# A graph network's first and attention-add stages: broadcast in pieces, turned product, sums taken with the add

## The diff under test

The source broadcast leaves `setup`: ScalarE's queue issues it in five pieces in the first stage, and VectorE waits for a piece before the first group that reads it. The product there takes the weights as the stationary side and 500 columns of a whole group at a time, four products for a group into one PSUM tile of 4 x 32 rows, which is copied to SBUF and turned back by four transposes; statistics and scales run two groups ahead, and TensorE transposes the next group before and after a group's products. In `add_attention` the add also gives row sums (accum_out), ScalarE squares the sum about a centre and sums the squares, and bn_stats stays for group 0 alone, to give the centre; the row loads are issued ahead of the bias, and loops are unrolled. The feed-forward stage works out mean and variance from these sums.

```diff
@@ setup
-                      (T.y[:], A.y.rearrange("(p t) c -> p t c", t=TILES)),
-                      (T.srcq_i[:].rearrange("p t q -> p (t q)"), A.src_tiled.unsqueeze(0).to_broadcast([PARTS, E])))
+                      (T.y[:], A.y.rearrange("(p t) c -> p t c", t=TILES)))
@@ l0_node_messages
-    hT = sb("hT", [128, 2, KC, PARTS])
+    hT = sb("hT", [128, 2, KC, GROUP * PARTS])
+    mT = sb("mT", [4 * F, 2, GROUP * PARTS])
...
-            def messages(g, b):
+            def messages(g):
+                if g % 4 == 0:
+                    dve.wait_ge(srcs_in[g // 4], 16)
...
-                for j in range(GROUP):
-                    dve.wait_ge(psM_ready, 1)
...
-                    nc.vector.tensor_copy(stage[:, b, j], psM[j % 2][0:PARTS].rearrange("p a f -> p (a f)")).then_inc(done, 1)
+                dve.wait_ge(psM_ready, 1)
...
+                nc.vector.tensor_copy(mT[:, b], psM[b][:]).then_inc(done, 1)
...
+                nc.vector.tensor_copy(stage[:, b], psR[b][0:PARTS]).then_inc(done, 1)
...
             statistics(0)
...
+            statistics(1)
+            for g in range(GROUPS):
+                if g + 2 < GROUPS:
+                    statistics((g + 2) % 4)
+                messages(g)
...
         @block.scalar
         def _(act):
+            for n in range(GROUPS // 4):
+                tiles = slice(n * SPAN, (n + 1) * SPAN)
+                act.dma_start(T.srcq_i[:, tiles].rearrange("p t q -> p (t q)"),
+                              src_tiled[n * SPAN * PARTS:(n + 1) * SPAN * PARTS].unsqueeze(0).to_broadcast([PARTS, SPAN * PARTS]))\
+                    .then_inc(srcs_in[n], 16)
...
+            def products(b):
+                pe.wait_ge(hT_ready, GROUP)
...
+                for c in range(4):
+                    last = nc.tensor.matmul(psM[b][c * F:(c + 1) * F], W.in2f[:, min(c, 1)], hT[:, b, c], start=True, stop=True)
...
+            def rows(b):
...
+                for j in range(GROUP):
+                    last = nc.tensor.transpose(psR[b][0:PARTS, j], mT[:, b, j * PARTS:(j + 1) * PARTS], T.ident[:])
...
+            def step(n, more=True):
+                after = (n + 1) % 4
+                if more:
+                    transpose(after, 0)
+                    transpose(after, 1)
+                products(n % 2)
+                if more:
+                    transpose(after, 2)
+                    transpose(after, 3)
+                rows(n % 2)
...
-                        for c in range(4):
-                            last = nc.tensor.matmul(psM[j % 2][0:PARTS, c], hT[:, j % 2, c], W.in2f[:, min(c, 1)],
-                                                    start=True, stop=True)
@@ add_attention
+            for b in range(2):
+                rows_dma(sp, rows[:, b], agg_t[:, b * GROUP:(b + 1) * GROUP], rows_in[b])
             sp.dma_start(bias_col[:], bias).then_inc(chip.sem("bias_in"), 16)
-            sp.wait_ge(chip.sem("bias_in"), 16)
...
+                nc.vector.scalar_tensor_tensor(xT[:, m, cols(g)], psT[g % 2][m][:], bias_col[:, m:m + 1], xT[:, m, cols(g)],
+                                               ALU.add, ALU.add, accum_out=T.sums[:, m, g:g + 1]).then_inc(done, 1)
...
-                    for m in range(KC):
-                        nc.vector.bn_stats(out=T.bn_stats[:, m, ds(i * 2 + b, 1)].rearrange("p a s -> p (a s)"),
-                                           in_=xT[:, m, cols]).then_inc(done, 1)
+            for m in range(KC):
+                nc.vector.bn_stats(out=first[:, m], in_=xT[:, m, cols(0)]).then_inc(done, 1)
...
+                    nc.scalar.activation(squares[:, m % 2], xT[:, m, cols(g)], ACT.Square, bias=T.centre[:, m:m + 1],
+                                         accum_out=T.squares[:, m, g:g + 1]).then_inc(adone, 1)
@@ norm_feed_forward
-                for m in range(KC):
-                    nc.vector.bn_aggr(out=mv[:, m], in_=T.bn_stats[:, m]).then_inc(done, 1)
...
+                do(nc.vector.tensor_reduce(mean[:], T.sums[:], AXIS.X, ALU.add),
+                   nc.vector.tensor_reduce(scale[:], T.squares[:], AXIS.X, ALU.add))
...
```

More of the change, by code:

```diff
@@ L234, in layernorm_scales, with l0_node_messages @@
     nc.gpsimd.tensor_tensor(shift, shift, rstd, ALU.mult).then_inc(normed, 1)
-def l0_node_messages(chip, sb, ps, x, T, W):
+def l0_node_messages(chip, sb, ps, x, src_tiled, T, W):
     nc = chip.nc
@@ L244, in l0_node_messages @@
     stats = sb("stats", [PARTS, GROUP, 6])
-    mv = sb("mv", [PARTS, 2, GROUP, 2])
-    rstd, shift = sb("rstd", [PARTS, 2, GROUP]), sb("shift", [PARTS, 2, GROUP])
+    mv = sb("mv", [PARTS, 4, GROUP, 2])
+    rstd, shift = sb("rstd", [PARTS, 4, GROUP]), sb("shift", [PARTS, 4, GROUP])
     h = sb("h", [PARTS, 2, D])
-    hT = sb("hT", [128, 2, KC, PARTS])
+    hT = sb("hT", [128, 2, KC, GROUP * PARTS])
+    mT = sb("mT", [4 * F, 2, GROUP * PARTS])
     stage = sb("stage", [PARTS, 2, GROUP, MSG])
     psT = ps("psT", 2, [128, KC, PARTS])
-    psM = ps("psM", 2, [128, 4, F])
+    psM = ps("psM", 2, [4 * F, GROUP * PARTS])
+    psR = ps("psR_m", 2, [128, GROUP, MSG])
     loaded, x_free = ([chip.sem(f"{name}_{n}") for n in range(4)] for name in ("x_loaded", "x_free"))
@@ L256, in l0_node_messages @@
     hT_ready, hT_free, psM_ready, psM_free = (chip.sem(n) for n in ("hT_ready", "hT_free", "psM_ready", "psM_free"))
+    mT_ready, psR_ready, psR_free = (chip.sem(n) for n in ("mT_ready", "psR_ready", "psR_free"))
+    srcs_in = [chip.sem(f"srcs_in_{n}") for n in range(GROUPS // 4)]
+    SPAN = 4 * GROUP
     done, var_ready = chip.sem("dve_done"), chip.sem("var_ready")
@@ L311, in statistics @@
                 dve.sem_inc(loaded[n], -ROWS_DMA)
-                layernorm_stats(chip, dve, lambda j: xin[n][:, j], stats, mv[:, n % 2], var_ready)
-            def messages(g, b):
-                tiles = ds(g * GROUP, GROUP)
+                layernorm_stats(chip, dve, lambda j: xin[n][:, j], stats, mv[:, n], var_ready)
+            def messages(g):
+                b = g % 2
+                tiles = slice(g * GROUP, (g + 1) * GROUP)
+                if g % 4 == 0:
+                    dve.wait_ge(srcs_in[g // 4], 16)
+                    dve.sem_inc(srcs_in[g // 4], -16)
                 nc.vector.tensor_tensor(T.same_src[:, tiles], T.srcq_i[:, tiles], bcast(T.src_i[:, tiles], PARTS),
                                         ALU.is_equal).then_inc(chip.sem("same_src_made"), 1)
-                dve.wait_ge(stored[b], ROWS_DMA)
-                dve.sem_inc(stored[b], -ROWS_DMA)
-                for j in range(GROUP):
-                    dve.wait_ge(psM_ready, 1)
-                    dve.sem_inc(psM_ready, -1)
-                    dve.sem_inc(hT_free, 1)
-                    nc.vector.tensor_copy(stage[:, b, j], psM[j % 2][0:PARTS].rearrange("p a f -> p (a f)")).then_inc(done, 1)
[L326 to L329, removed]
+                dve.wait_ge(psM_ready, 1)
+                dve.sem_inc(psM_ready, -1)
+                dve.sem_inc(hT_free, 1)
+                nc.vector.tensor_copy(mT[:, b], psM[b][:]).then_inc(done, 1)
+                dve.wait_ge(done, 1)
+                dve.sem_inc(done, -1)
+                dve.sem_inc(psM_free, 1)
+                dve.sem_inc(mT_ready, 1)
                 dve.wait_ge(chip.sem("dups_marked"), 1)
@@ L332, in messages @@
                 nc.vector.tensor_reduce(T.dup[:, tiles], T.earlier[:, tiles], AXIS.X, ALU.add).then_inc(done, 1)
-                dve.wait_ge(done, 1)
-                dve.sem_inc(done, -1)
-            statistics(0)
[L337 to L344, removed]
+                dve.wait_ge(stored[b], ROWS_DMA)
+                dve.sem_inc(stored[b], -ROWS_DMA)
+                dve.wait_ge(psR_ready, 1)
+                dve.sem_inc(psR_ready, -1)
+                nc.vector.tensor_copy(stage[:, b], psR[b][0:PARTS]).then_inc(done, 1)
+                dve.wait_ge(done, 2)
+                dve.sem_inc(done, -2)
+                dve.sem_inc(psR_free, 1)
+                dve.sem_inc(stage_ready[b], 1)
+            dve.sem_inc(psR_free, 2)
+            statistics(0)
+            statistics(1)
[3 more added lines that the diff above has]
+                messages(g)
             dve.wait_ge(hT_free, 2)
@@ L348, in _ @@
             dve.sem_inc(psM_free, -2)
+            dve.wait_ge(psR_free, 2)
+            dve.sem_inc(psR_free, -2)
         @block.scalar
         def _(act):
+            for n in range(GROUPS // 4):
[3 more added lines that the diff above has]
+                    .then_inc(srcs_in[n], 16)
             with act.Fori(0, GROUPS // 4):
@@ L358, in relu @@
                     def relu(j):
-                        nc.scalar.activation(h[:, j % 2], xin[n][:, j], ACT.Relu, bias=shift[:, b, j:j + 1],
-                                             scale=rstd[:, b, j:j + 1]).then_inc(h_ready, 1)
+                        nc.scalar.activation(h[:, j % 2], xin[n][:, j], ACT.Relu, bias=shift[:, n, j:j + 1],
```

(170 more changed lines are left out.)

## The computation

```python
h = relu(layernorm(x))                               # 10000 x 512
hs = h[:, :128] @ w_in2f_s / sqrt(128)               # 10000 x 32
hv = einsum('nbc,bf->nfc', h[:, 128:].reshape(n, 128, 3), w_in2f_v) / sqrt(128)
s, v = hs[src], hv[src]                              # the messages' rows, gathered per edge
...                                                  # edge products, segment_sum by dst, nodes
for l in range(2):
    ...                                              # q, k, v, scores, softmax over the edges, agg
    attn = agg.reshape(n, 512) @ Wo[l].T + bo[l]
    x = batchnorm(x + attn, g1[l], beta1[l])         # mean and variance over the 10000 nodes
    ff = relu(x @ W1[l].T + b1[l]) @ W2[l].T + b2[l]
    x = batchnorm(x + ff, g2[l], beta2[l])
```

## Baseline

| what | value |
|---|---|
| time, median of 3 | 4272.48 us (4266.44 to 4273.11) |
| the profiled execution's own time | 4276.68 us |
| its span | 4274.9 us |
| TensorE matmul busy | 3037.6 us (71%) |
| VectorE busy | 2071.2 us (48%) |
| GpSimd busy | 1759.4 us (41%) |
| ScalarE busy | 1382.6 us (32%) |
| moved | 563.65 MB, mean 132 GB/s |

### Its profile

One profiled execution on the slowest core, in us unless ns is written; L12 is line 12 of the kernel. 1 busy time (PEld: TensorE's weight loads), 2 busy tenths in 40 slices (PEclk: granted clock), 3 DMA queues, 4 the chain that ended last, 5 costly groups with the idle time before them and its releaser, 6 DMA issues. The chain is left out here.

```text
span 4274.9 us, 59926 instructions
## 1 busy us (share of the span) xinstructions
PE 3037.6 (71%) x13010; PEld 2366.9 (55%) x13010; DVE 2071.2 (48%) x3710; ACT 1382.6 (32%) x1997; POOL 1759.4 (41%) x1485
## 2 busy tenths in 40 slices
PE   4973321555767989788499649798978849964933
PEld 3961211444556767666378545676766637854532
DVE  2542221654552222255566488442225565648877
ACT  2542320005763434333233102343433323310255
POOL 1336646371110024477378306001447737830621
PEclk9995555557778999899799859899989979985965
DMA  5754442006752222377344456222237744445567
GB/s 173 219 162 87 88 115 37 0 2 192 215 169 75 91 86 92 108 219 215 116 122 130 121 142 182 85 91 87 91 106 215 219 123 122 130 122 143 176 188 218
DMA packets 330470, 563.65 MB, mean 132 GB/s; under 512 B 166761, under 2 KB 178414, under 8 KB 312636
## 3 DMA queue, kind: packets, MB, share of 16 engines
q1 hardware_dynamic: 144338, 397.10, 30.8%
q0 software_dynamic: 186048, 165.69, 16.4%
HBM read 294.08 MB, written 282.70 MB: 135 GB/s over the span
## 5 line engine op out<-in xcount | busy, mean ns | idle before, releaser
L1624 PE MATMUL psP<-w_high,x_high 128*125 128x512 f32 x1920 | 777.9, 405 | 196.6 <-PEq L1620 195.4
L1624 PE MATMUL psP<-w_high,x_low 128*125 128x512 f32 x1920 | 765.8, 399 | 0.0
L1624 PE MATMUL psP<-w_low,x_high 128*125 128x512 f32 x1920 | 763.6, 398 | 0.0
L1576 DVE TENSOR_TENSOR x_low<-xT,x_high 128x1000 fp32r<-128x1000 f32 (+1 forms) x320 | 300.6, 940 | 735.8 <-DVEq L1574 735.8
L1624 PEld LDWEIGHTS psP<-w_high,x_high 128*125 128x125 f32 x1920 | 360.4, 188 | 342.3 <-issue 257.6
L1534 ACT ACTIVATE row<-psP 125x512 f32<-125x512 f32 x480 | 287.8, 600 | 802.8 <-ACTq L1533 802.8
L1568 POOL TENSOR_TENSOR row<-row,bias_row 125x512 f32<-125x512 f32 x160 | 206.5, 1291 | 783.7 <-POOLq L1567 783.7
L1624 PEld LDWEIGHTS psP<-w_high,x_low 128*125 128x125 f32 x1920 | 360.1, 188 | 93.2
L1624 PEld LDWEIGHTS psP<-w_low,x_high 128*125 128x125 f32 x1920 | 361.3, 188 | 85.5
L1524 ACT ACTIVATE x_high<-xT 128x1000 fp32r (+3 forms) x320 | 266.0, 833 | 165.2 <-ACTq L1519 137.8
L1816 POOL DMA_INDIRECT v_rows<-v,src_i x160 | 211.9, 1324 | 173.3 <-issue 163.5
(11 more groups left out here) (287 smaller groups left out, 5557.6 us busy)
## 6 DMA issues: line engine op xcount, KB each, us to landing
k<-row SPq DMA_DIRECT2D x160, 224.0 KB
q<-row SPq DMA_DIRECT2D x160, 224.0 KB
v<-row SPq DMA_DIRECT2D x160, 224.0 KB
attn_rows<-agg SPq DMA_DIRECT2D x40, 896.0 KB
x_rows<-x_rows SPq DMA_DIRECT2D x80, 448.0 KB
agg_l<-xT SPq DMA_DIRECT2D x40, 448.0 KB
agg<-xT SPq DMA_DIRECT2D x20, 896.0 KB
xin_d<-in_x SPq DMA_DIRECT2D x40, 448.0 KB
```

What stands on the lines that cost most here:

```text
L1576: nc.vector.tensor_tensor(x_low[:, b], xs, x_high[:, b], ALU.subtract).then_inc(s["split_ready"], 1)
L1624: last = nc.tensor.matmul(psP[k % 4][0:PARTS], x[:, b, c, j * PARTS:(j + 1) * PARTS], w[:, c], start=n == 0, stop=n == len(parts) - 1)
```

## Forecast, written ahead of the run

The prediction took TensorE to bound the first stage and VectorE to be busy 34.48 us in 40 in the attention add. Savings of 54 and 28 us, 82 us together, gave 4192 us, between 4168 and 4226, faster with 0.95.

## Timing with the edit

The edit saved 1.7% of the run time.

The changed kernel takes 4199.56 us (4194.85 to 4202.46) against 4269.81 us of the kernel before beside it: a ratio of 0.9834 (95% interval 0.9817 to 0.9851), 70 us less. The forecast of 4192 us was 7.6 us too low, and its range holds the time.

A forecast was written before the change was run, and what follows sets the result against it.

The forecast's parts named there:

- its 54 us for the first stage: Setup and first stage: 38 us of broadcast wait removed plus 16 us from the new product, 54 us saved.
- The setup wait: Setup, 10 to 48 us: no engine works until the source broadcast arrives; moved in pieces behind first loads, all 38 us go.
- the product's term: First stage: cheaper products free 2.6 us a group, 52 us in 20 groups, of which 16 us were counted.
- The price of the new product: First stage: four products of 500 columns at 0.85 us each make 3.4 us a group, against 7.0 us before.
- The forecast's reason for counting so little of this: First stage: only 16 of 52 us, as relu, copies and transposes alternate and 5 MB of broadcast join busy DMA engines.
- The first stage of before as one at full clock: First stage, unchanged kernel: bound by TensorE, 48.30 us busy in 50 at full clock.
- The attention add, forecast at 28 us: Attention add: without bn_stats the next load goes sooner; a group falls from 6.0 to about 5.3 us, two layers 28 us.
- the forecast's strongest case against itself: Both stages: adds and squares at twice their length, broadcast starving first-stage loads; each gives back its gain, 4290 us.
- The 225 GB/s as a possible ceiling of the DMA: First stage: if 225 GB/s is the ceiling, 51 MB need 227 us, the stage gives 38 us, about 4206 us in all.
- The forecast 82 us: Whole kernel: 54 us from setup and first stage plus 28 us from two attention adds, 82 us saved.

## Looking back

### Why the prediction was right, with two terms mis-sized against each other

The main cause of the 70 us are three separate gains, each measured by itself: the turned product with the statistics ahead 32 us, the attention add 29 us, the broadcast in pieces 12 us. They make 73 us, so the parts add up within the intervals of the runs. In the traces the first stage ended 14.7 us earlier with the broadcast alone, 34.9 us with the product alone, and 48.5 us with both. The forecast had 38 us for the first, 16 for the second and 28 for the attention add. That its 54 us for the first stage came near 48.5 us is luck: one term was 23 us too large and the other 19 us too small.

**The setup wait, forecast as 38 us and counted in full: mis-sized.** The wait did go, as setup ended at 11 instead of 48 us. But with the broadcast alone moved, the first stage ended only 14.7 us earlier and the time fell by 12 us. While the broadcast ran alone, the mean busy share of the 16 DMA engines was 0.31, which is 5 of 16. The forecast did not ask which engines these are, and counted what the broadcast would cost the stage under the product's term. What shared those five engines waited: with the broadcast alone moved, the first group's statistics came 14 us instead of 7 behind the loads' start, and two groups took 19.1 us instead of 10.3; in the changed kernel it was 16 us, and two groups of 15.4 and 16.8 us instead of 8.9. With each piece split into 112 and 13 partitions the broadcast was done by 54 us instead of 89, the long groups were gone, and the stage ended 15 us earlier than in the changed kernel. The first statistics still came 11 us behind the loads, so a part of the delay is not the narrow transfer's; what it is was not run. The Trainium skill ("DMA: Bandwidth & Descriptors", "Why a DMA increments its semaphore by 16 and not by 1") says that a transfer runs on the largest number of engines up to 16 that divides the slowest dimension of both its sides: 5 for 125 partitions, 16 for 112. The trace agrees, with 0.31 for the broadcast alone; split, its queue took 46.1% of the 16 engines' time between 11 and 27 us, more than five of them could give, where it had taken 19.9%.

**The product, forecast at 16 us out of 52 that TensorE would gain: mis-sized the other way.** Alone it made the first stage 35 us shorter. The pace of a group fell from 10.5 to 9.0 us, 25 us over 17 groups, and the last two groups, with no statistics and no next group to transpose, took 4.7 and 4.1 us instead of 10.3. The product and the earlier statistics were not run apart.

The price of the new product was wrong twice, and the errors met. The forecast took 0.85 us for a product of 500 columns from a row of 10 records; but a product leaves two records, so these were five products of 1.70 us on average, and four of them in a row would make 6.8 us and free nothing of the 7.0 us for a group. What it did not foresee is that four products into four bands of 32 PSUM partitions run together: they took 1.04 us where the granted clock was 1.00 and 1.90 us where it was 0.50, hardly more than a single product of 500 columns (1.02 and 1.87 us). The Trainium skill ("TensorEngine Tiling (Array Packing)", "Key Properties") says that different tiles of the array can run products in parallel; products into four bands of PSUM would be such a case, and the trace agrees with a factor of 3.9. So the products took 1.7 us a group on average and the transposes back 0.9, and TensorE was relieved of 4.4 us a group instead of the forecast's 2.6.

The forecast's reason for counting so little of this, relu, copies and transposes alternating, is not the first thing that sets the new pace but the next. VectorE waited 2.6 us in each group for GpSimd, which worked on the scales of a later group before the mask that VectorE needed; with the mask first the wait was 0.7 us and a group took 8.3 us instead of 8.9, and then VectorE waited for the products, which stand behind transposes.

**The first stage of before as one at full clock: not borne out.** The rows print a granted clock of 1.00 there, but that trace has no clock entry before 316 us, and 1.00 is printed where there is none. All 320 transposes of that stage took 415 ns or more each; in the changed kernel they took at least 415 ns where the entry is 0.50 and at most 327 ns where it is 1.00. So by their length TensorE, the bound of that stage, ran at the lower of its two levels (1.2 GHz), and about a third of the transposes of the changed stage ran at the higher (2.4 GHz). How much of the product's 32 us is the clock's was not separated.

**The attention add, forecast at 28 us: right in its mechanism and its size.** bn_stats held back the next load, the load itself stayed (6.2 us from issue to the first transpose, 6.5 before), and a buffer's round fell from 11.9 to 10.0 us in the round read. A group fell from 5.9 us to 5.2 in the trace of the changed kernel and to 5.6 in three other traces with this code; forecast was 5.3. Over these four traces the two stages took 234.7 us together, over three with the old code 262.8: 28 us, and alone this part took 29 us off the time. The loads issued ahead of the bias and the unrolled loops came with it and were not run apart. The adds did not run at twice their length, which was the forecast's strongest case against itself: with the sum they follow each other every 0.66 us, and four took 2.68 us before.

**The 225 GB/s as a possible ceiling of the DMA: not one.** The changed stage ran at 266 GB/s, and at 303 with the pieces spread.

**The sum.** The forecast 82 us against 70 measured (64 to 78 by the interval). The profiled executions differ by 77.9 us, because the one of the kernel before took 6.9 us more than the median of its runs, and the one after 0.8 us less. The three stages give 82.6 us in these two traces, 5 us of them in a first attention add that was shorter than in any other trace with its code. Stages whose code is the same in both kernels took up to 7 us more in the profile after; the last projection with the softmax alone ranged from 338 to 354 us over the traces of this study, in kernels with the same code there.

### What to carry to other kernels

A wait for a transfer that is moved into a busy stage is not won until it is known how many DMA engines carry it: here a share of 5/16 while it ran alone meant five full engines, and the stage's own loads queued behind them. Before a row's mean becomes a price, count how many records one instruction leaves, and check a printed clock against the length of a known instruction. Where an engine that is busy 97% is relieved by a third, look for the next ring along the in-order queues: here a wait of VectorE for GpSimd, which does work for a later group first. Run each part alone before a total is explained; here one term was worth a third of its forecast and another twice, and only the parts showed it.

### What the runs showed of the hardware beyond what was expected

- Four products of 500 columns into four bands of 32 PSUM partitions ran in the time of one. Timelines of after, four products of 128 rows in the first stage and one of 20 rows in the next:

```profile
126.24 1.04 PE L408 MATMUL psM<-hT,w_in2f 128*32 128x500 f32 x8
171.10 1.90 PE L408 MATMUL psM<-hT,w_in2f 128*32 128x500 f32 x8
257.24 1.02 PE L588 MATMUL psH<-radial,w 20*32 20x500 f32 x2
265.01 1.87 PE L588 MATMUL psH<-radial,w 20*32 20x500 f32 x2
```

- In the changed first stage the granted clock was 0.73 on average with TensorE busy 31.77 us in 50, a mix of the two levels; what this cost was not measured. The lengths of the same transposes (shortest, median and longest in ns) tell the level where the trace has no clock entry. First the whole first stage of before, then two stretches of after, with granted clocks of 0.50 (100 to 103 us) and 1.00 (126.2 to 130 us):

```profile
L382 PE MATMUL psT<-ident,h x320: 415/415/450, 63.8 to 269.9; 125*128 125x125 f32 x160
L398 PE MATMUL psT<-ident,h x7: 415/415/470, 99.6 to 102.9; 125*128 125x125 f32 x7
L398 PE MATMUL psT<-ident,h x9: 274/279/303, 126.0 to 128.9; 125*128 125x125 f32 x9
```

- The sums taken with the add and the squares were nearly free. Timeline of after:

```profile
2391.36 0.18 ACT L2110 ACTIVATION_READ_ACCUMULATOR squares<-xT,centre 128x1 f32 x1
...
2391.48 0.08 DVE L2067 DVE_READ_ACCUMULATOR xT<-psT_x,bo_col,xT 128x1 f32 x1
2391.48 0.73 DVE L2067 SCALAR_TENSOR_TENSOR xT<-psT_x,bo_col,xT 128x500 f32<-128x500 f32 x1
```

  The adds follow each other every 0.66 us, and before they ran four in 2.68 us.
